# Moving the loads and splits of two stage openings into the stages before them

### Which function is being tuned?

```python
# layer 0
att = exp((x @ w_att - max_over_s) * temperature)              # 16 heads
v = einsum('bsi,ihk->bshk', x, values)                         # 16 x 64
attn = att[..., None] * cumsum(v, axis=1) / (att * counts + 1e-30)[..., None]
op = attn.reshape(B, S, 1024) @ operator + c[:, None, :]
res = relu(concat([x, op]) @ ff1 + ff1_bias) @ ff2 + ff2_bias + x
x1 = layernorm(res) * ln_gamma + ln_beta
# layer 1
mod = silu(c) @ w_ada + b_ada                                  # six shifts, scales and gates
h = ln(x1) * (1 + sc_msa) + sh_msa
q, k, v = split(h @ w_qkv + b_qkv, 3)                          # rope on the first 32 columns of q and k
attn = softmax(q k^T / sqrt(32) + rel_bias) @ v                # 16 heads of 32
x2 = x1 + g_msa * (attn @ w_out + b_out)
out = x2 + g_mlp * mlp(ln(x2) * (1 + sc_mlp) + sh_mlp)         # 512 -> 2048 (gelu) -> 512
```

### Which lines change?

The buffers of the q, k, v weights (`w_hi`, `w_lo`) now live from the opening stage on. Their three thirds are used, before the weights arrive, as `fx`, `x` and `c` of the first layer. The staging buffer is shared by the three stages, and serves as the row tiles `y`, `xt`, `z` of the first layer.

- `prepare` has one more piece: chunk 0 of x, loaded, and split on ACT and POOL. The first layer no longer loads or splits it.
- The first layer's last chunk is unrolled on TensorE, and also loads and splits the three thirds of the q, k, v weights, loads chunk 0 of the normalised rows, transposes and modulates it and splits it as `h`.
- `project_qkv` begins with its chunk 0 ready and its weights split. Its step rows move on POOL from before the loop to behind it.

The core of the diff:

```diff
 prepare:
+            (four(g["x_chunks"][0]), w["x_hi"], w["x_lo"]),
...
-            for n in range(NV, NP):
+            for n in range(NV, NP - 1):
                 load_piece(n)
             sp.wait_ge(bias_copied, 1 + START)
             for i in range(4):
                 sp.dma_start(g["bias_rows"][i], bias_sb[32 * i:32 * i + H1, :]).then_inc(bias_out, 16)
+            load_piece(NP - 1)
             sp.wait_ge(att_mm, 2 + START)
...
                 act.activation(att[:, b, :], ratio[:, b, :], ACT.Exp).then_inc(e_done, 1)
+            piece(NP - 1)
 first_layer, sync:
+            def load_third(i):
+                sp.dma_start(xt, g["w_qkv"][:, i * D:(i + 1) * D].rearrange("(k p) n -> p k n", p=P)
+                             ).then_inc(wq_in, 16)
...
-                if not last:
-                    sp.wait_ge(c_lo_done, n + 1 + START)
+                sp.wait_ge(c_lo_done, n + 1 + START)
+                if last:
+                    load_third(0)
+                else:
                     load_x(n + 1)
                 for m in range(4, MB):
                     sp.wait_ge(attn_done, n * MB + (m - 3) + START)
                     load_ratio(n, m)
+                if last:
+                    sp.wait_ge(wq_lo_done, 2 + START)
+                    load_third(1)
+                    sp.wait_ge(attn_done, NT * MB + START)
+                    sp.dma_start(xn0[:, :, :], g["xn_tiles"][0].rearrange("(t p) d -> p t d", p=P)).then_inc(xn0_in, 16)
+                    sp.wait_ge(wq_lo_done, 4 + START)
+                    load_third(2)
...
-            load_x(0)
 first_layer, tensor:
+            def transposes(k):
+                pe.wait_ge(h_done, max(k - 1, 0) + START)
+                for t in range(TT):
+                    mm = pe.transpose(ring[:, k % 2, t * P:(t + 1) * P], xn0[:, t, k * P:(k + 1) * P], g["ident_sb"][:, :])
+                mm.then_inc(tr_mm, 1)
...
-                pe.wait_ge(x_lo_done, n + 1 + START)
+                pe.wait_ge(x_lo_done, n + START)
...
+                if last:
+                    pe.wait_ge(xn0_in, 16 + START)
+                    transposes(0)
+                    transposes(1)
                 for t in range(TT):
+                    if last and t in (1, 2):
+                        transposes(t + 1)
 first_layer, scalar:
+            def upper_third(i):
+                act.wait_ge(wq_in, 16 * (i + 1) + START)
+                if i < 2:
+                    act.wait_ge(x_used, NT + START)
+                else:
+                    act.wait_ge(cumv_mm, NT * MB + START)
+                act.activation(over_hi[i], xt, ACT.Copy).then_inc(wq_hi_done, 1)
+
+            def modulate(k):
+                act.wait_ge(tr_mm, k + 1 + START)
+                act.wait_ge(h_lo_done, max(k - 1, 0) + START)
+                act.activation(h[:, k % 2, :], ring[:, k % 2, :], ACT.Identity, bias=g["mod_cols"][:, 1, k, 0:1],
+                               scale=g["mod_cols"][:, 0, k, 0:1]).then_inc(h_done, 1)
...
                 for m in range(2, MB):
+                    if last and m in (2, 6):
+                        upper_third((m - 2) // 4)
                     upper(n, m)
...
+                if last:
+                    modulate(0)
+                    modulate(1)
+                    upper_third(2)
+                    modulate(2)
+                    modulate(3)
                 root(n, 0)
 first_layer, vector:
                 if not last:
                     split_x(n + 1)
+                else:
+                    split_h(0)
+                    split_h(1)
...
+                    if t >= TT // 2 and last:
+                        split_h(t)
                     dve.wait_ge(res_mm, n * TT + (t + 1) + START)
...
             dve.wait_ge(rows_in, 64 + START)
-            split_x(0)
             running_sum(0)
 first_layer, gpsimd:
+                    if last and m % 4 >= 2:
+                        lower_third(m // 4, m % 2)
+                if last:
+                    lower_h(0)
+                    lower_h(1)
+                    lower_third(2, 0)
+                    lower_third(2, 1)
+                    lower_h(2)
+                    lower_h(3)
 project_qkv:
-            for k in range(KD):
-                if k >= 2:
-                    sp.wait_ge(w_lo_done, k - 1 + START)
-                sp.dma_start(stage[:, k % 2, :], g["w_qkv"][k * P:(k + 1) * P, :]).then_inc(w_in[k % 2], 16)
...
-            transposes(0, 0)
-            pe.wait_ge(w_lo_done, KD + START)
-            pe.wait_ge(small_in, 48 + START)
+            pe.sem_inc(tr_mm, KD)
...
-            split_h(0, 0)
-            step_rows()
+            pool.sem_inc(h_lo_done, KD)
             with pool.Fori(0, NT // 2 - 1) as i:
                 for s in range(2):
                     chunk(i * 2 + s, s, False)
+            step_rows()
             chunk(NT - 2, 0, False)
```

More of the change, by code:

```diff
@@ L59, in matmul3, with head @@
     return pe.matmul(out, w_lo, x_hi, start=False, stop=stop)
+def head(t, k, m):
+    return t[:, m // KD, k, m % KD * P:(m % KD + 1) * P]
 def prepare(nc, g, w):
@@ L73, in prepare @@
         table = sb("table", [NB, 32])
-        shifted = sb("shifted", [NB, 4, 512])
+        rows_then_ratio = sb("rows_then_ratio", [P, 4, 512])
+        shifted = rows_then_ratio[0:NB, :, :]
         bias_sb = sb("bias_sb", [P, 512])
@@ L79, in prepare @@
         xk = sb("xk", [P, KD, S])
-        stage = sb("stage", [P, NS, 2048])
-        fv_hi, fv_lo = sb("fv_hi", [P, KD, D], F32R), sb("fv_lo", [P, KD, D], F32R)
+        stage = w["stage"]
+        fv_hi, fv_lo = w["x_hi"], w["x_lo"]
         op_hi, op_lo = w["v_hi"], w["v_lo"]
@@ L92, in prepare @@
         amax_all = sb("amax_all", [P, B])
-        att = sb("att", [P, B, CH])
-        den = sb("den", [P, B, CH])
-        ratio = sb("ratio", [P, B, CH])
+        att, den = rows_then_ratio[:, 0:B, :], rows_then_ratio[:, B:2 * B, :]
         ps = ctx.enter_context(nc.psum_tensor("ps0", [P, 8, 512], FP32))
@@ L98, in prepare @@
         ada_in_sb = xk[:, :, :].rearrange("p (s a) n -> p s (a n)", s=2)
+        ratio = ada_in_sb[:, 0, 6 * D:].rearrange("p (b n) -> p b n", b=B)
         table_in = sem("table_in")
@@ L142, in prepare @@
         four = lambda ap: ap.rearrange("(k p) n -> p k n", p=P)
+        parts = lambda t, k: t[:, :, k:k + 2, :].rearrange("p s k n -> p k s n")
         PIECES = [
[L145 to L148, removed]
+            (four(g["ff1"][D:2 * D, :]), fv_hi, fv_lo),
+            (halves(g["operator_t"], 0), parts(op_hi, 0), parts(op_lo, 0)),
+            (halves(g["operator_t"], 2), parts(op_hi, 2), parts(op_lo, 2)),
+            (four(g["ff1"][0:D, :]), w["fx_hi"], w["fx_lo"]),
             (four(g["ff2"]), w["f2_hi"][:, :, :], w["f2_lo"][:, :, :]),
-            (halves(g["values"], 0), w["v_hi"][:, 0:2, :], w["v_lo"][:, 0:2, :]),
-            (halves(g["values"], 2), w["v_hi"][:, 2:4, :], w["v_lo"][:, 2:4, :]),
+            (halves(g["values"], 0), parts(w["v_hi"], 0), parts(w["v_lo"], 0)),
+            (halves(g["values"], 2), parts(w["v_hi"], 2), parts(w["v_lo"], 2)),
+            (four(g["x_chunks"][0]), w["x_hi"], w["x_lo"]),
         ]
         NP, NV = len(PIECES), 3
-        staged = lambda n: stage[:, n % NS, :].rearrange("p (k n) -> p k n", k=PIECES[n][0].shape[1])
+        landed = lambda n: stage[:, n % NS, :].rearrange("p (k n) -> p k n", k=PIECES[n][0].shape[1])
+        staged = lambda n: landed(n) if PIECES[n][0].shape[1] == KD else landed(n).rearrange("p k (s n) -> p k s n", s=2)
         COLS = {0: 1, 1: 0, 3: 3, 4: 2}
@@ L170, in load_piece @@
                     sp.wait_ge(lo_done, n - NS + 1 + START)
-                sp.dma_start(staged(n), PIECES[n][0]).then_inc(stage_in[n % NS], 16)
+                sp.dma_start(landed(n), PIECES[n][0]).then_inc(stage_in[n % NS], 16)
             def load_ada(k):
@@ L247, in _ @@
                 for k in range(KD):
-                    mm = matmul3(pe, ring[:, m % 2, :], op_hi[:, k, m * P:(m + 1) * P], op_lo[:, k, m * P:(m + 1) * P],
+                    mm = matmul3(pe, ring[:, m % 2, :], head(op_hi, k, m), head(op_lo, k, m),
                                  fv_hi[:, k, :], fv_lo[:, k, :], k == 0, k == KD - 1)
@@ L294, in _ @@
                 act.activation(w["m_hi"][:, m, :], ring[:, m % 2, :], ACT.Copy).then_inc(m_hi_done, 1)
-            for n in range(NV + 2, NP):
+            for n in range(NV + 2, NP - 1):
                 piece(n)
@@ L374, in first_layer @@
         NT = B * NCH
-        xt = sb("xt1", [P, KD, CH])
-        x_hi, x_lo = sb("x_hi", [P, KD, CH], F32R), sb("x_lo", [P, KD, CH], F32R)
-        c_hi, c_lo = sb("c_hi", [P, KD, CH], F32R), sb("c_lo", [P, KD, CH], F32R)
+        row_tile = lambda i: w["stage"][:, i, :].rearrange("p (t n) -> p t n", n=CH)
+        y, xt, z = row_tile(0), row_tile(1), row_tile(2)
+        x_hi, x_lo, c_hi, c_lo = w["x_hi"], w["x_lo"], w["c_hi"], w["c_lo"]
+        h_hi, h_lo = w["v_hi"], w["v_lo"]
         ones = sb("ones1", [P, 1])
```

(146 more changed lines are left out.)

### What did one profiled run look like?

One profiled execution on the slowest core, in us unless ns is written; L12 is line 12 of the kernel. 1 busy time (PEld: TensorE's weight loads), 2 busy tenths in 40 slices (PEclk: granted clock), 3 DMA queues, 4 the chain that ended last, 5 costly groups with the idle time before them and its releaser, 6 DMA issues. The chain is left out here.

```text
span 3917.7 us, 51244 instructions
## 1 busy us (share of the span) xinstructions
PE 3595.7 (92%) x17212; PEld 2249.3 (57%) x17212; DVE 2285.3 (58%) x4614; ACT 1463.0 (37%) x2602; POOL 2300.1 (59%) x1177
## 2 busy tenths in 40 slices
PE   6799998599699999999999999999985869999998
PEld 3677776477444444444444444444431758888787
DVE  3254645344498888888888888888851632222222
ACT  2111111222116566666666665656664021111111
POOL 1344443343218888888888888888886423333333
PEclk8899999799859999999999999999997989999999
DMA  6422231445630332123233213233002930000000
GB/s 240 137 98 95 68 125 43 158 177 192 185 77 8 68 66 63 40 44 69 63 66 69 50 30 66 63 69 66 12 18 62 333 116 33 32 32 32 32 32 33
DMA packets 188947, 319.52 MB, mean 82 GB/s; under 512 B 64371, under 2 KB 80915, under 8 KB 178839
## 3 DMA queue, kind: packets, MB, share of 16 engines
q1 hardware_dynamic: 180501, 310.88, 27.4%
q10 hardware_dynamic: 8256, 6.29, 0.7%
HBM read 219.18 MB, written 103.69 MB: 82 GB/s over the span
## 5 line engine op out<-in xcount | busy, mean ns | idle before, releaser
L1426 POOL TENSOR_TENSOR probs<-probs 128x1024 f32<-128x1024 f32 x640 | 1508.3, 2392 | 267.2 <-ACT probs L1305 265.5
L1305 ACT ACTIVATE probs<-ps 128x512 f32<-128x512 f32 x2048 | 1087.7, 601 | 707.7 <-DVE ps L1358 358.6
L1342 DVE TENSOR_REDUCE mx<-ps 128x1 f32<-128x512 f32 x1344 | 867.3, 684 | 129.2 <-PE ps L1200 127.0
L1200 PE MATMUL ps<-k,q 126*128 126x512 f32 x2048 | 823.8, 437 | 48.1 <-DMA v<-v_d 32.7
L1205 PE MATMUL ps<-q,k 128*128 128x512 f32 x2048 | 810.1, 430 | 37.9 <-DMA q<-m_lo 37.9
L1205 PEld LDWEIGHTS ps<-q,k 128*128 128x128 f32 x2048 | 373.8, 191 | 546.2 <-DVE mx L1342 157.6
L1215 PE MATMUL ps<-probs,v 128*32 128x512 f32 x4096 | 548.6, 608 | 3.8 <-ACT cx L1279 2.7
L1200 PEld LDWEIGHTS ps<-k,q 126*128 126x128 f32 x2048 | 403.4, 198 | 234.6 <-ACT probs L1305 88.7
L1337 DVE CUSTOM_DVE_ANT_0 trash<-ps,wide 128x512 f32<-128x512 f32 x704 | 471.2, 684 | 44.9 <-PE ps L1200 32.8
L1881 POOL TENSOR_TENSOR u_lo<-u,u_hi 128x512 fp32r<-128x512 f32 x128 | 175.8, 1375 | 447.6 <-DVE u_hi L1831 447.6
L1358 DVE TENSOR_TENSOR ps<-ps,wt 128x256 f32<-128x256 f32 (+2 forms) x704 | 278.3, 439 | 219.4 <-PE ps L1205 219.4
(11 more groups left out here) (211 smaller groups left out, 4735.6 us busy)
## 6 DMA issues: line engine op xcount, KB each, us to landing
rb<-ratio_d SPq DMA_DIRECT2D x128, 128.0 KB, 5.0
q<-q_hi_d SPq DMA_DIRECT2D x32, 512.0 KB, 9.1
k<-k_hi_d SPq DMA_DIRECT2D x32, 512.0 KB, 11.7
x<-x_d SPq DMA_DIRECT2D x16, 1024.0 KB, 5.5
xk<-in_x_t SPq DMA_DIRECT2D x8, 1024.0 KB, 11.4
xt<-in_x_chunks SPq DMA_DIRECT2D x8, 1024.0 KB, 7.4
y<-in_x_tiles SPq DMA_DIRECT2D x8, 1024.0 KB, 5.3
x_d<-z SPq DMA_DIRECT2D x8, 1024.0 KB, 4.3
```

Of the source, the lines that this page charges most:

```text
L1200: pe.matmul(out, q[0:MROW, u, a, qt * P:(qt + 1) * P], k[0:MROW, u, a, kc * CH:(kc + 1) * CH], start=True, stop=True).then_inc(unit_mm, 1)
L1305: act.activation(pe_ring[:, t % RING, a, :], bank(n, u, at["score", t, a]), ACT.Exp).then_inc(exp_done, 1)
L1342: dve.tensor_reduce(out, scores, AX.X, ALU.max).then_inc(unit_max, 1)
L1426: pool.tensor_tensor(out, other, last, ALU.add).then_inc(added, 1)
```

### How fast was the old version?

| what | us |
|---|---|
| time before, median of 3 runs | 3916.55 (3914.99 to 3917.73) |
| the profiled execution's own time | 3919.49 |
| its span | 3917.7 |
| TensorE busy | 3595.7 (92% of the span) |
| VectorE, GpSimd, ScalarE busy | 2285.3, 2300.1, 1463.0 |

### Faster or slower?

The edit saved 0.58% of the run time.

The changed kernel took 3893.84 us (median of 4 runs, 3887.82 to 3898.32), the kernel before, timed beside it, 3916.11 us (3914.99 to 3917.73). The ratio is 0.9942 with a 95% interval of 0.9925 to 0.9959: faster by 0.6%, about half of the 41.5 us that were forecast (from 3916.5 to 3875), and outside the range.

The account below looks back on a forecast made before the run. TensorE was taken to set the pace of the first layer and projection, so only the two openings where it stands still could pay: 3916.5 - 30 - 12 + 0.5 = 3875 us, range 3865 to 3889.

Parts of the forecast that it names:

- The projection's opening: Start of the projection: first matmuls about 0.5 us after the barrier, 31.7 us removed; net 30 us.
- The last chunk: First layer's last chunk: added transposes (4 us at slow clock), splits and loads delay its end by 1 to 3 us.
- three 1 MB loads behind each other: First layer's last chunk: the added weight loads, counted within its estimated delay of 1 to 3 us.
- The first layer's opening: Start of the first layer: c_lo ready at about 122 against 133.95, so 12 us gained.
- The small rows: First layer's opening: c path starts some 3 us earlier, with one 1 MB load fewer ahead of these rows.
- The x split in the opening stage: Opening stage: splitting x there, together with the later step rows on POOL, costs zero to 1 us.
- The late step rows: Projection: step rows later on POOL, together with the x split in the opening stage, cost zero to 1 us.
- The rival that was named: Last chunk and projection: unhidden loads and late step rows cost 50 us against 42 gained, 3925 us; slower 0.02.

### Why was the prediction right in direction and wrong in size?

The main cause of the measured gain is that the projection no longer opens by itself. From the last store of the first layer to the first projection matmul it took 40.80 us before and 8.95 us after. With the projection's opening put back and the new opening of the first layer kept, the kernel took 3910.1 us instead of 3896.6 us, although that kernel has no stall in the last chunk. With the stall gone on both sides the moved opening is worth 3910.1 - 3881.4 = 28.7 us. The main cause why only half of the forecast arrived is one load that was issued too late. With nothing but the load of the first weight third issued ahead of the two stores of the seventh chunk, and not behind them, the kernel took 3881.4 us instead of 3896.6 us, and 3881.0 us in a second set; that is inside the range that was forecast. In the traces, up to the first projection matmul, the account is 31.9 us gained at that opening, 6.6 us at the first layer's, 13.9 us lost in the last chunk and 4.5 us in the chunks between (0.9 us in a second trace): 20.1 us.

- **The projection's opening, forecast at 31.7 us less.** Right: 31.85 us by the trace. The forecast had the first matmul start with the barrier, and it did, and no wait for biases or tables took the place of the old ones: TensorE's only waits behind it were the 5.7 us for the modulation of later chunks, as before.
- **The last chunk, forecast to end 1 to 3 us later.** This is the step that failed. The forecast said that the added splits run "in idle time" and allowed for "three 1 MB loads behind each other", but never asked when the first of them is issued. The code writes it behind a wait for the low part of the running sum (c_lo), whose buffer it takes over, and which was done at 609.88 us. But the sync queue works in order, and what stands before the load are the two stores of the chunk before, which wait for that chunk's layer norm, and the load of the residual rows. In the trace the load went out at 631.47 us; in the kernel that has it ahead of the two stores, at 607.40 us. The split of the third stood ahead of `a_hi`, the high part of the weighted result that TensorE needs next, on ACT, which waited 15.56 us, and TensorE 10.92 us. The stall came back in each trace that had the late load (10.9, 11.1 and 11.4 us) and in none of the five without it. The chunk took 73.8 us instead of 59.9 us, and 61.0 us with the load early: so the added work itself costs 1 us, as the forecast had it, and the wait with the clock's fall 13 us. Whether the split put behind `a_hi` on ACT would have done as well was not tried.
- **In-order queues.** `a_hi` had its input by 626.9 us, when the multiplication on VectorE that makes it ended (start 626.18, 0.68 us), and began at 641.48 us, directly behind the split. The Trainium skill says of this, in "PSUM — Partial Sum Buffer", section "Engine vs sequencer instructions": "ScalarE/VectorE/GpSimdE queues are strict FIFO". The trace agrees, with those 14.6 us.
- **The clock.** After the 10.92 us in which TensorE did nothing, its first matmul took 0.79 us instead of 0.39 us, and the granted clock of the window from 640 to 660 us was 0.81 instead of 1.00; from 643 to 647 us it was 0.50, the lower of its two levels (1.2 of 2.4 GHz). The stall so cost some 2 us more than its length: the chunk grew by 13.9 us, 1 us of it for the added work and 10.9 us for the wait.
- **The first layer's opening, forecast at 12 us less.** Over-sized. TensorE took up the running sum 8.25 us earlier in the trace, and the lead was 6.6 us at the first store. Two terms were off. The small rows did not land 3 us sooner for one load fewer ahead of them: VectorE waited 11.65 us for them instead of 12.84 us. And the wait of 8.88 us for c_lo, which the forecast saw, let the clock fall again (the next matmul took 0.80 us, and the granted clock was 0.52 from 125 to 129 us), which it did not price. The third part of the gap is no term of the forecast: the stage began 1.7 us later in this trace. In a second trace of the same kernel it began 1.1 us earlier than before, and the first store came 9.6 us earlier. From the stage's first load to its first store the five traces with the new opening take 101.9 to 102.7 us, the three without it 109.3 to 110.4 us. By medians the new opening is worth 8.9 us alone, 9.4 us (7 us by the ratios) beside the moved projection opening without the stall, and nothing (1.0 us the other way) with the stall in place; the last of the three stays unexplained: the profiled runs still had 9.0 us between them at the attention stage.
- **The x split in the opening stage, forecast at zero to 1 us.** Not refuted. It runs on GpSimd from 80.09 to 84.80 us beside VectorE's product of `att` and `counts`, and the two such products took 7.82 us instead of 3.49 us (the rows are in the last section). The ratios were stored 4.7 us later (93.66 instead of 88.97 us), but the matmuls behind the modulation weights, which end the stage, began only 0.5 us later (95.48 instead of 94.95 us). The next stage began 1.7 us later in this trace and 1.1 us earlier in the second one, so no delay by the split is shown.
- **The late step rows, put at zero to 1 us together with that split.** Right: they ran on GpSimd from 936.69 to 946.18 us, in its idle time, and TensorE has no wait for them.
- **The rival that was named**, three loads that hold back the last chunk, did come in part: 14 us instead of the 50 us that it was put at together with a stall by the step rows, and of the 42 us that it needed to turn the sign. It came by another way: not the three loads behind each other, but the place of the first in the queue.

### What carries over to other kernels?

When work for a later stage is put into an earlier one, ask of each load not only when its buffer is free, but what stands before it on the queue that issues it; a store that waits for the end of a chunk holds back all loads written behind it. A split whose input comes by DMA holds back all that stands behind it on an in-order engine: have its load out a whole phase earlier, or put it behind the work that TensorE needs next (the second was not tried here). The place of one load was worth 15 us, of the 37.6 us that the change brought with the load early (33.9 us in a second set). And when an effect of some 5 us is to be read, compare landmarks inside the trace as well as end times, since the stages behind can vary by as much.

### What was not expected of the hardware?

- Two products on VectorE with both inputs in SBUF took 7.82 us together instead of 3.49 us when a subtraction on GpSimd ran beside the second. After:

```profile
77.52 7.82 DVE L348 TENSOR_TENSOR rows_then_ratio<-rows_then_ratio,counts 128x512 f32<-128x512 f32 x2
80.35 4.99 DVE L348 TENSOR_TENSOR rows_then_ratio<-rows_then_ratio,counts 128x512 f32<-128x512 f32 x1
80.09 4.71 POOL L371 TENSOR_TENSOR wqkv_lo<-stage,wqkv_hi 128x2048 fp32r<-128x2048 f32 x1 [0.21 <-ACT wqkv_hi L290]
```

  Before:

```profile
77.16 3.49 DVE L338 TENSOR_TENSOR den<-att,counts 128x512 f32<-128x512 f32 x2
70.51 9.00 POOL L361 TENSOR_TENSOR v_lo<-stage,v_hi 128x2048 fp32r<-128x2048 f32 x2 [14.49 <-ACT v_hi L281]
```

  The first row of after is the pair, the second the second of the two alone. It took 4.99 us (80.35 to 85.34), until half a microsecond after the subtraction ended at 84.80; before, with GpSimd idle, it took 0.68 us. The first of the pair ran beside an older subtraction (`v_lo`) in both kernels and took 2.89 us before and 2.90 us after, so it too was held up. The pair took 7.8 us in all five traces with the x split in this stage, and 3.5 us in the two where that split was moved back out of it, with the same buffers, so the buffers are not the cause. The Trainium skill states in "SBUF — State Buffer", section "Who interferes with whom", that a `tensor_tensor` with both inputs in SBUF contends with GpSimd's reads. The trace agrees: 4.99 instead of 0.68 us.
- Stages that no edit touched differed by up to 7.7 us between two traces (3183.2 and 3191.0 us from the first projection matmul to the end). In the eight traces the last matmuls of the opening stage began anywhere from 93.0 to 98.0 us, in no order that follows the edits.
